# Attention: where a head group's value matmuls and their eviction stand in the order of work

### Which function is being tuned?

```python
h = s4d_kernel(log_dt, x, B, inv_A_real, A_imag, 1024)      # (16, 128, 1024)
h = h + attention(layernorm(h), w_qkv, b_qkv, w_out, b_out)
h = h + ffn(layernorm(h), gate_w, base_w, base_b, lora_A, lora_B)

def attention(x, ...):                                      # 32 heads of 32 features
    q, k, v = split(x @ w_qkv.T + b_qkv)
    scores = q @ k.T / sqrt(32) + alibi[head]               # then the causal mask
    return (softmax(scores) @ v) @ w_out.T + b_out

def ffn(x, ...):                                            # a base layer and the top 2 of 8 LoRA experts
    return x @ base_w.T + base_b + 2.0 * sum_e(w_e * (x @ A_e.T) @ B_e.T)
```

### What was edited?

The value matmuls of group g-1 (`weigh`) are issued in group g, after its first wide piece and directly ahead of its transposes. On VectorE the multiply by the inverse sums moves with them, to behind `invert` and ahead of `probs` of group g; on ScalarE the query eviction goes ahead of `attended_high`. The last group's stand at the end as before.

```diff
@@ tensor
             fill(first)
+            if g:
+                weigh(g - 1, 0)
+                weigh(g - 1, 1)
             transposes(g, 0)
             transposes(g, 1)
             fill(second)
...
             sums_turned(g, 0)
             sums_turned(g, 1)
             fill(third)
-            weigh(g, 0)
-            weigh(g, 1)
+        weigh(NG - 1, 0)
+        weigh(NG - 1, 1)
@@ scalar
             exps(g, 0)
             exps(g, 1)
+            leave_all("Q", first)
             if g:
                 attended_high(g - 1)
-            leave_all("Q", first)
             for u in CAST_EARLY.get(g, ()):
                 weight_high(nc, act, M, S, u)
@@ vector
+        def attended(g):
+            dve.wait_ge(pv_filled, 2 * g + 2)
+            dve.wait_ge(r_out, g + 1)
+            if g:
+                dve.wait_ge(a_low, g)
+            tt(att, banks[:, PV, 0:TOK], rT[:, :], ALU.mult).then_inc(att_ready, 1)
...
             invert(g, 0)
             invert(g, 1)
+            if g:
+                attended(g - 1)
             probs(g, 0)
             probs(g, 1)
             if g:
...
                 score(g + 1, 0)
                 score(g + 1, 1)
-            dve.wait_ge(pv_filled, 2 * g + 2)
-            dve.wait_ge(r_out, g + 1)
-            if g:
-                dve.wait_ge(a_low, g)
-            tt(att, banks[:, PV, 0:TOK], rT[:, :], ALU.mult).then_inc(att_ready, 1)
+        attended(NG - 1)
         attended_low(NG - 1)
```

### What did one profiled run look like?

The page is one execution under the profiler, slowest core; times in us unless marked ns, Lnnn a source line. Parts: engine busy times, 40 slices in busy tenths (PEclk is TensorE's granted clock), DMA queues, the critical chain, the costliest instruction groups (busy, mean ns, idle before and its releaser), DMA issues. The chain is left out here.

```text
span 217.5 us, 4100 instructions; the slowest of 8 cores (216.7 to 217.5 us)
## 1 busy us (share of the span) xinstructions
PE 183.5 (84%) x1451; PEld 155.7 (72%) x1451; DVE 130.8 (60%) x401; ACT 143.0 (66%) x355; POOL 146.2 (67%) x127
## 2 busy tenths in 40 slices
PE   0097009657999999999999899999989999999995
PEld 0042004656898888998898898989967788888894
DVE  3999978457467396017346677677576263881611
ACT  6998993999759762628578878958958806750000
POOL 4000999899990999991917997997997984651000
PEclk9999655955699999999999999999999999999999
DMA  5970500000485005650099960640494005000202
GB/s 103 319 270 2 187 6 0 3 0 2 139 247 199 0 2 193 194 194 0 3 270 310 318 264 3 214 178 0 157 279 152 3 0 193 2 3 0 80 19 96
DMA packets 4628, 25.02 MB, mean 115 GB/s; under 512 B 640, under 2 KB 1024, under 8 KB 2048
## 3 DMA queue, kind: packets, MB, share of 16 engines
q1 hardware_dynamic: 4608, 24.76, 35.0%
HBM read 23.71 MB, written 1.05 MB: 114 GB/s over the span
## 5 line engine op out<-in xcount | busy, mean ns | idle before, releaser
L179 POOL TENSOR_TENSOR w_low<-w_raw,w_high 128x512 fp32r<-128x512 f32 x72 | 94.0, 1343 | 22.5 <-ACT w_high L164 22.5
L164 ACT CAST w_high<-w_raw 128x2048 fp32r<-128x2048 f32 x20 | 37.9, 1903 | 0.1
L373 POOL TENSOR_TENSOR s_w<-s_g,s_e 128x512 f32<-128x512 f32 x16 | 21.7, 1383 | 19.3 <-DVE s_g L501 18.3
L946 PE MATMUL banks<-x_high,w_low 128*128 128x256 f32 x128 | 33.0, 295 | 0.0
L946 PE MATMUL banks<-x_high,w_high 128*128 128x256 f32 x128 | 31.5, 282 | 0.0
L1159 ACT ACTIVATE at_scores<-at_scores,at_minima 128x128 f32<-128x128 f32 x64 | 24.8, 391 | 6.2 <-DVE at_minima L1262 6.2
L946 PEld LDWEIGHTS banks<-x_high,w_low 128*128 128x128 f32 x128 | 24.4, 190 | 1.4 <-issue 1.2
L946 PEld LDWEIGHTS banks<-x_high,w_high 128*128 128x128 f32 x128 | 24.4, 191 | 0.1
L710 PEld LDWEIGHTS banks<-s_w,s_v 128*64 128x64 f32 x256 | 15.4, 210 | 7.2 <-issue 7.0
L710 PE MATMUL banks<-s_w,s_v 128*64 128x64 f32 x256 | 16.3, 297 | 4.9 <-ACT h L603 4.9
L946 PE MATMUL banks<-x_low,w_high 128*128 128x256 f32 x128 | 17.9, 283 | 0.0
(11 more groups left out here) (206 smaller groups left out, 432.3 us busy)
## 6 DMA issues: line engine op xcount, KB each, us to landing
w_raw<-weights SPq DMA_DIRECT2D x20, 1024.0 KB, 7.9
out<-ff_result SPq DMA_DIRECT2D x3, 256.0 KB, 2.4
ff_lora_a_gate<-la_gate SPq DMA_DIRECT2D x1, 544.0 KB, 8.5
at_out_b<-out_b SPq DMA_DIRECT2D x1, 512.0 KB, 4.5
ff_base_b<-base_b SPq DMA_DIRECT2D x1, 512.0 KB, 5.6
ff_lora_b<-lora_bt SPq DMA_DIRECT2D x1, 512.0 KB, 9.3
s_pack<-pack SPq DMA_DIRECT2D x1, 448.0 KB, 5.3
out<-ff_result SPq DMA_DIRECT2D x2, 128.0 KB, 1.7
```

Of the source, the lines that this page charges most:

```text
L164: nc.scalar.copy(M.high[k][:, :], M.raw[k][:, :]).then_inc(S.w_high, 1)
L179: ins = nc.gpsimd.tensor_tensor(out=M.low[k][:, piece], in0=M.raw[k][:, piece], in1=M.high[k][:, piece].bitcast(F32), op=ALU.subtract)
L373: ins = ptt(out=w[:, r, :, :, :], in0=spread(G[:, :, chunk(k)].rearrange("p c s -> p s c"), 3, NA), in1=spread(E[:, :, chunk(k)].rearrange ...
L946: ins = nc.tensor.matmul(*operands, start=(m == 0), stop=(m == ALL3 - 1))
```

### How fast was the old version?

| what | value |
|---|---|
| time, median of 3 runs | 219.26 us (219.08 to 219.29) |
| the profiled execution: its time, its span | 219.23 us, 217.5 us |
| spans of the 8 cores | 216.7 to 217.5 us |
| busy: PE, DVE, ACT, POOL | 84%, 60%, 66%, 67% |
| PE busy from 120 to 130 us, POOL there | 9.45 us, 10.00 us |
| granted TensorE clock from 80 to 190 us | 1.00 |
| PE's waits from 95 to 172 us | 1.7 us in 3 (scores, for at_probsT), 0.2 us in 1 (inverse sums, for att_low) |
| POOL's waits for w_high from 100 to 172 us | 15.3 us in 5 |
| starts of two wide matmuls (128x256) in a row | 0.12 us apart |
| starts of the first two wide matmuls after a value block | 0.22 us apart (118.25 and 118.47) |

### Faster or slower?

The kernel now needs 1.2% more time.

The kernel after the change takes 221.58 us (median of 4 runs, 221.50 to 222.48) against 219.27 us before on the same chip. The ratio is 1.0116, with a 95% interval of 1.0089 to 1.0142: 2.3 us slower.

A forecast was written before the change was run, and what follows sets the result against it. The prediction took a two-group loop through VectorE, ScalarE and GpSimd as the bound, not TensorE. Added delays of 1.8 us (two turns), about 0.1 (group 1) and 0.4 (group 7) summed to +2.3 us: 221.5 us, range 220.4 to 222.5.

The forecast's parts named there:

- a loop through ScalarE and GpSimd: Attention stage: vector scores, exponentials, attended_high, early cast, GpSimd's two units and alibi set the pace, 17.53 us per two groups.
- the copy of the inverse sums holds the multiply: VectorE's multiply waits behind invert(g, 1), whose copy ends at 148.6 us; the early cast starts 0.9 us later per turn.
- The sum of 2.3 us: Whole kernel: 1.8 us from two turns, about 0.1 from group 1 and 0.4 from group 7, slower.
- The two turns: Turns through groups 3 and 5, delaying the scores of 5 and 7: 0.9 us each, 1.8 us slower.
- Group 1: Attention group 1: the value block comes earlier by its own length, so only about 0.1 us is lost.
- Group 7: Attention group 7: the multiply stands ahead of the probabilities' copies, for which the sums' transposes wait: 0.4 us slower.
- TensorE saves 1.4 us: Joining value matmuls to transposes saves TensorE two changes of kind per group, 7 x 0.2 us, little of it counting.
- the rival outcome: Attention stage: the casts have slack, TensorE keeps its 1.4 us, time 217.9 us; chance 0.06 for faster by over 0.2%.

### Why was the prediction right, and where a term missed?

The main cause of the 2.3 us: on ScalarE, which works through its list in order, the early weight cast stands behind the rounding of the attended values, and that rounding now waits for VectorE's multiply, which the change put behind the second copy of the inverse sums. In group 5 the wait is 0.88 us. The cast starts GpSimd's work on two units, GpSimd then makes the alibi for the next odd group's scores, and those lead to the next cast. This loop took 17.53 us per two groups and takes 18.39 us now. With the cast alone put ahead of the rounding the changed kernel took 218.23 us, which is 3.3 us less than the change and 1.0 us less than the kernel before.

- **That a loop through ScalarE and GpSimd sets the pace, and not TensorE, though it waits only 1.9 us:** right. With the alibi made between GpSimd's two units, the unchanged kernel took 217.23 us in place of 219.24, and its TensorE had no wait left in the stage.
- **That the copy of the inverse sums holds the multiply, and the cast starts 0.9 us later in each turn of two groups:** right, 0.86 us. With the multiply moved ahead of the second invert the time was 219.88 us, 1.7 us less than the change.
- **The sum of 2.3 us:** the whole agreed (2.31 us), its parts less well. The two turns gave 0.87 + 0.84 us for the forecast 1.8. Group 1 gave 0.32 us for 0.1: from TensorE's turning (transposing) of the inverse sums of group 0 to the cast in group 1 it is 113.64 - 105.06 = 8.58 us on core 4, against 113.41 - 105.15 = 8.26 us. There the copies are short (0.23 us), and the query eviction starts 0.75 us earlier, since the values no longer stand ahead of its matmuls. But the rounding, which was done ahead of that eviction before, now stands between it and the cast and delays the cast by 1.07 us. Of this, 0.60 us are idle time in which it waits for the multiply, and the multiply for the moved values, and 0.37 us are the rounding's own, which the forecast does not name in this group. Group 7 gave 0.30 us for 0.4: from GpSimd's start on two units in group 5 to the turned sums of group 7 it is 169.57 - 151.84 = 17.73 us on core 5, against 17.43 us. Together 2.33 us. The three misses, -0.09, +0.22 and -0.10 us, cancel, which is luck.
- **That TensorE saves 1.4 us, 0.2 us per group, by two changes between narrow and wide matmuls fewer:** wrong, and this is the term that failed. It had no part in the predicted time, but it was the price of the rival outcome, 217.9 us, in which TensorE sets the pace and keeps the saving. From the turned sums of group 0 to the first wide matmul behind the transposes of group 1 all the same work is done in 113.63 - 105.15 = 8.48 us before and 113.52 - 105.06 = 8.46 us after: 0.02 us. With the odd groups' alibi made between GpSimd's two units, which takes the loop away, two groups say the same: TensorE's turn is 16.92 us in the unchanged order, and 17.48 us less its one wait of 0.57 us, that is 16.91 us, in the changed one. (With the values alone put back, the changed kernel took 221.74 us, the same within its interval, but there TensorE doesn't set the pace.)

TensorE, group 1, the kernel before, then after (core 4 of each):

```profile
111.88 1.12 PE L946 MATMUL banks<-x_low,w_high 128*128 128x256 f32 x8
112.84 1.04 PE L974 MATMUL banks<-ident,at_scores 128*128 128x128 f32 x8
113.63 0.36 PE L946 MATMUL banks<-x_high,w_low 128*128 128x256 f32 x1
```

```profile
111.05 1.12 PE L946 MATMUL banks<-x_low,w_high 128*128 128x256 f32 x8
112.09 0.64 PE L992 MATMUL banks<-at_probsT,at_v 128*32 128x128 f32 x16
112.67 1.09 PE L974 MATMUL banks<-ident,at_scores 128*128 128x128 f32 x8
113.52 0.36 PE L946 MATMUL banks<-x_high,w_low 128*128 128x256 f32 x1
```

Eight wide matmuls are 0.12 us apart, so the next one would start 0.96 us after the first. Before the change the transposes do start there (112.84 - 111.88): the change from wide matmuls to transposes costs nothing, so the joining can't save it. The transposes block takes 0.79 us before and 0.85 us behind the values, which takes back over half of the 0.1 us that the first wide matmuls behind the values lost. Of the two changes of kind, one was free and the other was mostly paid elsewhere.

### What carries over to other kernels?

An engine that waits for only 1.9 us of a stage of 77 us need not set its pace: look for work that starts at once after a wait, on every engine, and add up the links from one such start to the next; if they close on the stage's period, a delay on a link counts in full, as the 0.86 us per turn did here. In a list that an engine works through in order, an operation that has become late delays all that stands behind it, so when its input is moved, move it behind what others wait for: here one exchange on ScalarE turned 2.3 us lost into 1.0 us won. Price a change of kind between matmuls from the two starts around each edge, not from one edge taken for all.

### What did the runs show of the hardware?

VectorE's copy between SBUF tiles (128 x 128) takes 0.23 us beside an idle GpSimd; beside a busy one it ends as a rule when GpSimd next changes its instruction, so after 0.2 to 1.4 us, by how far off that is. The Trainium skill says in "SBUF — State Buffer", section "Who interferes with whom", that a VectorE instruction in a two-port mode, which a copy can enter, contends with GpSimd for a shared port pair, and that whichever issues first has the pair for its whole instruction while the other is blocked. The trace agrees: the copy at 148.50 on core 5 after the change took 0.62 us and ended at 149.12, just behind GpSimd's change at 149.00.

Unexpected was core 4 in the profiled execution after the change. VectorE, then GpSimd:

```profile
147.52 2.76 DVE L1276 COPY _inverse_sums_by_feature<-at_inverse_sums 128x128 f32<-128x128 f32 x1
```

```profile
147.08 2.54 POOL L179 TENSOR_TENSOR w_low<-w_raw,w_high 128x512 fp32r<-128x512 f32 x2
...
149.56 0.64 POOL L889 TENSOR_SCALAR at_alibi<-at_alibi 128x512 f32<-128x512 f32 x1
```

The copy of the first inverse sums took 2.76 us: GpSimd changed its instruction near 148.3 and at 149.56, and the copy ended only at 150.28, when GpSimd had run out of work at 150.20. On that core this turn took 153.34 - 134.01 = 19.33 us in place of 18.4 us, and the execution 222.48 us in place of 221.5. So such a copy missed more than one of GpSimd's changes here, and what stood behind it waited as long; why it missed them stays open.
